# A decoder layer on eight cores: 64x64 tiles for the attention's small products, and the state branch's first half as sums on TensorE

## The chip, the cores and the metric

The kernel runs on the 8 cores of one Trainium2 chip. Each core computes 128 of the 256 token rows of one of four batch entries; two cores share an entry and exchange nothing. Each core has TensorE (matmuls and weight loads), VectorE, ScalarE, GpSimd and SyncE, which here only issues DMAs. The metric is the device time of the slowest core in microseconds. The profile is that of one execution, on core 4.

## The reference

One layer with the norm behind each of its three parts (B = 4, L = 256, D = 256, all f32):

```python
x = layernorm(x + attn(x))              # 16 heads of 16, a delta rule:
    # S_t = S_{t-1} + k_t (beta_t (v_t - S_{t-1}^T k_t))^T ;  o_t = S_t^T q_t
x = layernorm(x + ssm(ctx, z=x))        # 256 channels, 16 states each:
    # u = silu(conv(in_proj ctx)); delta = softplus(dt_proj dt_lo + b); A = -exp(A_log)
    # state_t = state_{t-1} exp(delta_t A) + delta_t u_t B_t ;  y_t = sum_n state_t C_t
    # y = (y + D u) * silu(x)
x = layernorm(x + experts(x))           # 2 shared, 16 routed, top 4 by a sigmoid score
```

## The kernel before, in words

**Attention.** It is computed over all 256 steps in 16 chunks of 16 steps. Channels lie on partitions, so a half of the channels (128) holds 8 heads of 16. The products of one head are 16 wide. `products` packs `HT` heads into one tile of `TP = HT * 16` rows and columns, block diagonal, and issues `NT = 128 / TP` such tiles on the array's diagonal for each half and chunk. With `HT = 2` that is four 32x32 tiles. Every f32 matmul shows in the trace as two records and two weight loads, so one call of `products` is 8 matmul records. To make the block-diagonal weights, ScalarE (`tile_k`, `tile_t`, `tile_u`, `tile_s`, the copies in `P`) and VectorE (`UW`, `GQ`) write one masked copy for each of the `HT` heads of a tile.

The steps on TensorE are P0 to P3 (k with k and q inside a chunk), then UW, GQ and H (over halves of the chunks), the recurrence S1 to S14 (one chunk after the other, TensorE and ScalarE in turn), base and O. Between P and UW, VectorE solves the triangular systems (`solve0` to `solve2`). Behind O come `ms` (mean square), `on`, `wo` and the first norm.

**State branch.** `rows` gives B, C and the low-rank dt; B and C go through memory (`scr_x`) and come back broadcast to all partitions (`bc_b`, `bc_c`). `softplus` (ScalarE, then GpSimd) gives `delta`. Eight rounds of two states follow, each over 256 steps: decays on ScalarE, inputs `delta*u*B` on GpSimd, a scan and the product with C on VectorE, and the sum over states on TensorE (`sum_states`). The states live in a ring of four buffers, so GpSimd waits for the sum four rounds back (`s_summed`). A core needs y only for its own 128 steps; on a core with the first half, B's first 128 columns are zeroed by `is_second` and its context is placed in the last 128 steps.

**Order.** All queues are written by a planner (`Plan.play`) when the program is made: it gives each operation a duration and its inputs, counts a stop of `FETCH` after every `BLOCK` records of TensorE, and takes at each step the operation that can start first; of several, the one with the longest way to the end. Every engine then runs its list in order. `FILL` puts matmuls on zeros (128x512, bf16) ahead of some TensorE steps, 38 of them ahead of the first UW and 9 ahead of `wo`. SyncE loads `b1`, `b2` and `w2` behind the broadcasts.

Of the kernel before, what the change touches and what calls it, by code (L numbers as in the profile page):

```python
# [14 lines left out]
F32 = mybir.dt.float32  # L15
# [33 lines left out]
HT = 2  # L49
# [11 lines left out]
NH = 4  # L61
NBC = 4
BCS = DS // NBC


WIDTHS = dict(ident=P, blk=P, eye16=C, mask_p=C, bias=6, head_mask=HT, head_minus=HT, head_eye=HT * C, convw=2 * DC, convb=2,
              dtb=2, alog=2 * DS, dskip=2, onorm=1, own=2)
# [5 lines left out]
RTD = 96  # L73

# [101 lines left out]
def attention(op, eye, conv):  # L176

    k = op("pe", "k", 0, 1.9, takes=["k"], ins=8)
# [9 lines left out]
    tile_k = op("act", "tile_k", 0, 1.3, [kn])  # L188
# [9 lines left out]
    for w in range(4):  # L198
        p = op("pe", f"P{w}", 0, 1.1, [p, qn], takes=[f"P{w}"], ins=64)
        d = op("dve", f"P{w}", 0, .55, [p, d, beta])  # L200
        a = op("act", f"P{w}", 0, .8, [d, a], frees=[f"P{w}"])
# [3 lines left out]
    tile_t = op("act", "tile_t", 0, 1.3, [s])  # L205
# [9 lines left out]
    for c in range(2):  # L215
        uw.append(parts(f"UW{c}", PARTS, .5, [tile_t, a, vt, *uw], [f"UW{c}"], 16))
    for c in range(2):
        w_.append(op("dve", f"UW{c}", 0, .7, [uw[c], *w_]))
        u_.append(op("act", f"UW{c}", 0, .4, [w_[c], *u_], frees=[f"UW{c}"]))
        p = parts(f"GQ{c}", PARTS, .55, [w_[c], *gq], [f"GQ{c}"], 16)  # L220
        gq.append(op("dve", f"GQ{c}", 0, 1.3, [p], frees=[f"GQ{c}"]))
        h_.append(parts(f"H{c}", PARTS, .6, [u_[c], *h_], [f"H{c}"], 16))
    tile_u = op("act", "tile_u", 0, 1.3, [u_[1]])
    s = op("act", "H0", 0, .2, [h_[0]])
    tile_s, base, o = [], [], []
    for c in range(1, NREC + 1):
        p = op("pe", f"S{c}", 0, .35, [s, gq[c // CH], h_[c // CH]], ins=16)
        s = op("act", f"S{c}", 0, .2, [p], frees=[f"H{c // CH}"] * (c in (CH - 1, NREC)))
        if c in (CH - 1, NREC):
            tile_s.append(op("act", f"tile_s{c // CH}", 0, .85, [s, h_[c // CH]]))  # L230
    for c in range(4):
        base.append(parts(f"base{c}", PARTS // 2, .6, [tile_u, *base], ["O"] * (c == 0), 16))
    for c in range(2):
        o.append(parts(f"O{c}", PARTS, .6, [base[3], tile_s[c], gq[1], *o], [], 16))
# [10 lines left out]
def work():  # L245
# [7 lines left out]
    rows = op("pe", "rows", 0, 1.0, [u], takes=["xdbl"], ins=2)  # L253
    dtlo = op("act", "rows", 0, 1.0, [rows, tables], frees=["xdbl"])
    kept = op("sp", "rows", 0, .3, [dtlo], lag=2.3)
    bcs = [op("sp", "bc", j, .9, [kept], lag=3.5) for j in range(NBC)]
    op("sp", "weights", 0, 5.0, bcs)
    dt = op("pe", "dt", 0, 1.0, [dtlo], takes=["dt"], ins=2)
    dt = op("act", "dt", 0, 4.0, [dt], frees=["dt"])
    du = op("pool", "dt", 0, 5.0, [dt])  # L260
    zero = op("dve", "zero", 0, .2)
    decay, add, scan, dbu, sums = None, {}, {}, {}, {}
    for i in range(NIT):
        decay = op("act", "decay", i, 1.7, [du, zero, scan.get(i - 2), decay])
        on_pool = i in POOL_DBU
        dbu[i] = op("pool" if on_pool else "dve", "dbu", i, 2.5 if on_pool else 1.1, [du, bcs[NS * i // BCS], sums.get(i - NH), dbu.get(i - 1)])
        scan[i] = op("dve", "scan", i, 2.35, [decay, dbu[i]])
        add[i] = op("dve", "add", i, .65, [scan[i]])
        sums[i] = op("pe", "sum", i, 1.0, [add[i], sums.get(i - 1)], takes=["ysum"] * (i == 0), ins=4)
# [38 lines left out]
def decoder_layer(nc, xk_d, ctx_d, const_d, qvb_d, xproj_d, dtproj_d, late_d, router_d, b1_d, b2_d, w1_d, w2_d, out_d):  # L308
    turns, order = PLAN.turns, PLAN.order
    scr_x = nc.dram_tensor("scr_x", (2 * DS, L), F32).ap()  # L310

    with ExitStack() as ctx:
# [12 lines left out]
        xk = sb("xk", [P, KT, 2 * L])  # L325
        cx = sb("cx", [P, L + DI])
        const = sb("const", [P, C_ALL])
        qvb = sb("qvb", [P, KT, 3 * D])
        xproj = sb("xproj", [P, 2, RTD + DR])
        dtproj = sb("dtproj", [P, DI])  # L330
        late = sb("late", [P, KT, 2 * D + NE])
        router = sb("router", [P, NE * NE + NE])
        b1 = sb("b1", [P, F])
        b2 = sb("b2", [NX, D])
        w1 = sb("w1", [P, KT, F])
        w2 = sb("w2", [P, FT, D])
# [10 lines left out]
        bc_b = sb("bc_b", [P, DS, L])  # L347
        bc_c = sb("bc_c", [P, DS, OWN])
        decay = [sb(f"decay{i}", [P, NS, 2, L]) for i in range(2)]
        hst_all = sb("hst_all", [P, NH, NS, 2, L])  # L350
# [35 lines left out]

        hst = [hst_all[:, i, :, :, :] for i in range(NH)]

# [10 lines left out]
        hid = flat(bc_b[:, :, :])[:, 0:F]  # L399
        hT = flat(hst_all[:, :, :, :, :])[:, 0:FT * OWN].rearrange("p (f t) -> p f t", f=FT)  # L400
# [9 lines left out]
        convb, dtb, dskip, onorm = col("convb"), col("dtb"), col("dskip"), col("onorm")  # L410
# [24 lines left out]
        s_scan, s_hc, s_summed, s_y = sem("s_scan"), sem("s_hc"), sem("s_summed"), sem("s_y")  # L435
# [15 lines left out]
        def state_inputs(engine, i):  # L451
            h = hst[i % NH]
            return engine.tensor_tensor(h, du[:, :, :].unsqueeze(1).broadcast_to([P, NS, 2, L]),  # L453
                                        bc_b[:, NS * i:NS * i + NS, :].unsqueeze(2).broadcast_to([P, NS, 2, L]), ALU.mult)

# [3 lines left out]
        def _(sp):  # L459
            sp.dma_start(xk[:, :, :], xk_d.rearrange("(k p) n -> p k n", p=P)).then_inc(s_xk, 16)  # L460
            sp.dma_start(const[:, :], const_d).then_inc(s_const, 16)
            sp.dma_start(qvb[:, :, :], qvb_d.rearrange("(k p) n -> p k n", p=P)).then_inc(s_qvb, 16)
            sp.dma_start(router[:, :], router_d).then_inc(s_router, 16)
# [5 lines left out]
            def keep_rows():  # L469
                sp.wait_ge(s_rows, 2)  # L470
                sp.dma_start(scr_x, rows[:, :]).then_inc(s_kept, 16)

            def spread_rows(j):
# [4 lines left out]
                sp.dma_start(bc_c[:, n:n + BCS, :], scr_x[DS + n:DS + n + BCS, L - OWN:L].partition_broadcast(P)).then_inc(s_bc_c[j], 16)  # L478
# [21 lines left out]
        def _(pool):  # L500
# [8 lines left out]
            def softplus():  # L509
# [4 lines left out]
                link(pool.tensor_tensor(flat(delta[:, :, :]), flat(delta[:, :, :]), sp_l[:, :], ALU.add))  # L514
                pool.wait_ge(s_u, 1)
                pool.tensor_tensor(du[:, :, :], delta[:, :, :], u[:, :, :], ALU.mult).then_inc(s_du, 1)
# [8 lines left out]
            def inputs(i):  # L525

                if i == min(POOL_DBU):
                    pool.wait_ge(s_du, 1)
                pool.wait_ge(s_bc_b[NS * i // BCS], 16)
                if i >= NH:  # L530
                    pool.wait_ge(s_summed, i - NH + 1)
                state_inputs(pool, i).then_inc(s_dbu, 1)

            link(pool.memset(half_power[:, :], -0.5))
            for name, which in order["pool"]:
# [4 lines left out]
                elif name == "fin":  # L540
                    rstd(2, 1)
                elif name == "dt":
# [5 lines left out]
        def _(pe):  # L548
# [17 lines left out]
            def state_rows():  # L566
# [4 lines left out]
                for e in range(2):  # L571
                    mm = pe.matmul(o[0:RTD + DR, 0:L], xproj[:, e, :], u[:, e, :], start=(e == 0), stop=(e == 1))
                filled("xdbl", mm)

            def dt_all():
                pe.wait_ge(s_dtproj, 16)
                pe.wait_ge(s_dtlo, 1)
                o = fill("dt")
                for e in range(2):
                    mm = pe.matmul(o[:, L * e:L * e + L], dtproj[RTD:RTD + DR, P * e:P * e + P], dtlo[RTD:RTD + DR, :], start=True, stop=True)  # L580
                filled("dt", mm)

            def sum_states(i):
# [3 lines left out]
                if i == 0:  # L587
                    pe.wait_ge(s_const, 16)
# [799 lines left out]
```

## Time and profile before

| | us |
|---|---|
| median of 3 runs | 163.34 (163.22 to 164.02) |
| the profiled execution | 162.17 |
| its span, first to last instruction, core 4 | 160.4 |
| TensorE busy, matmul / weight load | 112.0 / 76.8 (2055 records each) |
| VectorE busy | 81.7 |
| ScalarE busy | 51.5 |
| GpSimd busy | 33.1 |
| the chain that ended last: TensorE / "issue" / VectorE | 42% / 25% / 17% |
| the line of the small products (L607) in that chain | 15% |

The span is cut in 40 equal slices of 4.01 us; a digit is a busy share in tenths, or the granted TensorE clock in tenths of 2.4 GHz. "Issue" is time in which an engine waited for nothing that the profile shows. L607 is the line in `products` that issues all small matmuls.

### The profile page before, as it was taken

The page shows a single profiled execution, that of the slowest core. Times are in us where ns is not written, and L with a number is a line of the kernel's source. Part 1 is how long each engine was busy: PE and PEld are TensorE (multiplying, and loading weights), DVE is VectorE, ACT ScalarE, POOL GpSimd, SP SyncE. Part 2 cuts the span into 40 slices and gives each one's busy share as a digit, 9 for nine tenths or more (in the row PEclk, how much of TensorE's full clock was granted, in tenths as well). Part 3 has the DMA queues.
Part 4 walks back from the last instruction along what each step waited for, and adds up shares of the span by engine and source line. Part 5 has one row for each costly group of instructions (what it writes and reads, how often), then busy time and mean ns, then how long its engine had stood idle before and what let it go on. Part 6 is the DMA issues. An engine that isn't in the chain of part 4 may idle for free.

```text
span 160.4 us, 4616 instructions; the slowest of 8 cores (157.0 to 160.4 us)
## 1 busy us (share of the span) xinstructions
PE 112.0 (70%) x2055; PEld 76.8 (48%) x2055; DVE 81.7 (51%) x140; ACT 51.5 (32%) x114; POOL 33.1 (21%) x23
## 2 busy tenths in 40 slices
PE   7949919999723104082666669826999999999970
PEld 2536618544523104061565656522574465778850
DVE  0282327999369932923084000999347468733111
ACT  3007973674473000057043412243302110211300
POOL 0000000005999800018000006950002100000001
PEclk9999985899985555555555555895699999999998
DMA  5999930009689998991000000000000000000000
GB/s 148 254 282 317 339 113 4 2 12 120 101 244 263 135 236 223 323 325 60 4 8 4 4 4 4 0 4 0 0 0 0 0 0 0 4 0 2 0 0 33
DMA packets 8654, 14.32 MB, mean 89 GB/s; under 512 B 641, under 2 KB 6331, under 8 KB 8507
## 3 DMA queue, kind: packets, MB, share of 16 engines
q1 hardware_dynamic: 8203, 13.66, 31.5%
q10 hardware_dynamic: 432, 0.38, 0.9%
q8 instruction: 16, 0.26, 0.7%
q14 instruction: 3, 0.02, 0.1%
HBM read 13.87 MB, written 0.16 MB: 87 GB/s over the span
## 4 chain that ended last, share of the span: by engine, by line
PE 42%; issue 25%; DVE 17%; POOL 6%; DMA 5%; ACT 2%; SPq 1%; POOLq 0%; DVEq 0%; ACTq 0%
PE bank L607 15%; PE bank L790 7%; PE bank L600 6%; DMA qvb<-in_qvb 5%; POOL hst_all L453 5%; PE bank L590 4%; PE bank L768 3%; DVE two L1116 2%; PE bank L622 2%; DVE hst_all L1077 1%; DVE two L1109 1%; PE bank L638 1%; PE bank L779 1%; DVE tt L1110 1%; PE bank L732 1%
## 5 line engine op out<-in xcount | busy, mean ns | idle before, releaser
L1077 DVE TENSOR_TENSOR_SCAN hst_all<-decay,hst_all 128x1024 f32<-128x1024 f32 x8 | 24.5, 3068 | 18.6 <-POOL hst_all L453 14.0
L453 POOL TENSOR_TENSOR hst_all<-du,bc_b 128x1024 f32<-128x1024 f32 x8 | 24.8, 3129 | 38.0 <-PE bank L590 37.9
L600 PE MATMUL bank<-zeros 128*128 128x512 bf16 x115 | 29.1, 408 | 1.2 <-DVE zeros L1262 1.2
L607 PE MATMUL bank<-vkp,tiles 32*32 32x32 f32 (+1 forms) x768 | 13.3, 215 | 13.5 <-issue 12.5
L600 PEld LDWEIGHTS bank<-zeros 128*128 128x128 bf16 x115 | 11.7, 103 | 15.4 <-issue 3.2
L607 PEld LDWEIGHTS bank<-vkp,tiles 32*32 32x32 f32 x768 | 11.8, 137 | 14.7 <-issue 13.1
L590 PE MATMUL bank<-hst_all,const 128*128 128x256 f32 x32 | 13.3, 565 | 4.7 <-DVE hst_all L1083 4.7
L879 ACT ACTIVATE decay<-delta,neg_a 128x255 f32<-128x255 f32 x32 | 13.4, 495 | 5.3 <-DVE hst_all L1077 4.0
L607 PE MATMUL bank<-k_uv,tiles 32*32 32x16 f32 x240 | 5.1, 210 | 13.8 <-issue 13.8
L590 PEld LDWEIGHTS bank<-hst_all,const 128*128 128x128 f32 x32 | 8.2, 275 | 8.1 <-DVE hst_all L1083 6.7
L768 PE MATMUL bank<-w,x3T 128*128 128x352 f32 x36 | 11.8, 464 | 0.0
L790 PE MATMUL bank<-w,hst_all 128*128 128x256 f32 (+1 forms) x50 | 11.6, 381 | 0.1
L607 PEld LDWEIGHTS bank<-k_uv,tiles 32*32 32x32 f32 x240 | 4.5, 150 | 14.1 <-issue 14.1
L522 POOL TENSOR_SCALAR ln_r<-ln_mv 128x1 f32<-128x1 f32 (+1 forms) x3 | 0.7, 222 | 48.5 <-DVEq L1040 48.5
L790 PEld LDWEIGHTS bank<-w,hst_all 128*128 128x128 f32 (+1 forms) x50 | 9.4, 190 | 2.1 <-ACT hst_all L994 0.4
L607 PE MATMUL bank<-qke,tiles 32*32 32x48 f32 (+1 forms) x496 | 7.6, 211 | 3.7 <-issue 3.7
L1083 DVE TENSOR_TENSOR hst_all<-hst_all,bc_c 128x512 f32<-128x512 f32 x8 | 9.1, 1154 | 0.4 <-DVE qke L1192 0.2
L607 PEld LDWEIGHTS bank<-qke,tiles 32*32 32x32 f32 x496 | 6.9, 125 | 4.9 <-issue 4.5
L622 PE MATMUL bank<-xk,qvb 128*128 128x256 f32 x24 | 7.6, 474 | 2.1 <-DMA qvb<-in_qvb 2.1
L512 POOL TENSOR_TENSOR sp_w<-sp_w,sp_z 128x512 f32<-128x512 f32 x1 | 1.3, 1266 | 37.2 <-ACT sp_w L868 37.2
L607 PE MATMUL bank<-v_silu,tiles 32*32 32x16 f32 x224 | 6.5, 213 | 3.4 <-issue 3.3
L994 ACT ACTIVATE hst_all<-bank 128x512 f32<-128x512 f32 (+1 forms) x7 | 3.9, 551 | 14.2 <-PE bank L779 13.8
(137 smaller groups left out, 138.4 us busy)
## 6 DMA issues: line engine op xcount, KB each, us to landing
w<-in_w SPq DMA_DIRECT2D x3, 1056.0 KB, 16.0
bc_b<-scr_x SPq DMA_DIRECT2D x4, 512.0 KB, 11.6
w<-in_w SPq DMA_DIRECT2D x1, 1664.0 KB, 24.0
b<-in_b SPq DMA_DIRECT2D x1, 1584.0 KB, 22.4
w<-in_w SPq DMA_DIRECT2D x1, 1536.0 KB, 29.2
bc_c<-scr_x SPq DMA_DIRECT2D x4, 256.0 KB, 12.4
qvb<-in_qvb SPq DMA_DIRECT2D x1, 768.0 KB, 8.7
late<-in_late SPq DMA_DIRECT2D x1, 528.0 KB, 10.6
```

Source lines behind the costliest of these rows:

```text
L453: return engine.tensor_tensor(h, du[:, :, :].unsqueeze(1).broadcast_to([P, NS, 2, L]), bc_b[:, NS * i:NS * i + NS, :].unsqueeze(2).broadca ...
L590: mm = pe.matmul(o[:, 0:2 * OWN].rearrange("p (e t) -> p e t", e=2), ident, hst[i % NH][:, n, :, L - OWN:L], start=(i == 0 and n == 0), st ...
L600: pe.matmul(bank[IDLE_BANK][:, 0:IDLE_N], zeros[:, 0:P], zeros[:, :], start=True, stop=True)
L607: mm = pe.matmul(o[r, at], w.rearrange("p g n -> p (g n)"), moving[r], start=start, stop=stop, skip_group_check=True)
L622: mm = pe.matmul(to, w, xT[:, kt, :], start=(kt == 0), stop=(kt == KT - 1))
L768: mm = pe.matmul(o[:, 0:FB], x3T[:, kt, :], w1[:, kt, FB * j:FB * j + FB], start=(kt == 0), stop=(kt == KT - 1))
L790: pe.matmul(o[:, 0:D], hT[r, f, :], w2[r, f, :], start=(f == 0), stop=False)
L879: act.activation(decay[i % 2][:, n, e, 1:L], delta[:, e, 1:L], ACT.Exp, scale=neg_a[:, e, NS * i + n:NS * i + n + 1]).then_inc(s_decay, 1)
L994: signal(act.activation(flat(hT[0:r, f_, :]), take(key)[0:r, 0:P * (f_.stop - f_.start)], ACT.Copy), s_hT, which + 1, key)
L1077: dve.tensor_tensor_scan(h, flat(decay[i % 2][:, :, :, :]), h, 0.0, ALU.mult, ALU.add).then_inc(s_scan, 1)
L1083: dve.tensor_tensor(h, h, bc_c[:, NS * i:NS * i + NS, :].unsqueeze(2).broadcast_to([P, NS, 2, OWN]), ALU.mult).then_inc(s_hc, 1)
L1116: note(dve.tensor_tensor(two[c][:, :].rearrange("p (s t r) -> p s t r", s=HC, t=HC), left[:, c, :, :].unsqueeze(2).broadcast_to([P, HC, HC ...
```

## The change

1. `HT` becomes 4: each small tile is 64x64 with four heads, and `products` issues two tiles instead of four. Each step that makes block-diagonal weights writes four masked copies instead of two.
2. The first 128 steps of the state branch are no longer scanned. The state at their end is a sum over steps, `sum_t exp(A * sum_{s>t} delta_s) * delta_t * u_t * B_t`. For it `u` is transposed (`u_columns`), `dt` is made with the steps on partitions, a matmul with a strict triangle (`tri`) gives the later sums of delta, eight 512-column matmuls (`exponents`) with diagonal matrices of A (`diag_a`, made by GpSimd in w2's place) give the exponents, ScalarE takes their exponentials, VectorE multiplies by `delta*u`, and 64 one-column matmuls (`carried`) sum over the steps. The result is put ahead of each scan (`first_states`). The scans, their inputs and decays cover 128 steps (129 with the start), all sixteen states have a place of their own, and `s_summed` is gone.
3. The bias of dt becomes a ninth row of the dt product, so softplus has two wide ScalarE instructions instead of four.
4. B's broadcast is half as long. `b1` shares its place with the inputs of the projections and is loaded behind `s_conv` and `s_v`; `w2` is loaded when all eight exponentials are made.
5. The planner has new durations and `BLOCK` 128 instead of 256, and the stages other than the state branch lose their lead of 20 in its choice between equals.

```diff
-HT = 2
+HT = 4
-BLOCK, FETCH = 256, 3.75
-SSM = ("decay", "dbu", "scan", "add", "sum", "bc")
-AHEAD = {"ssm": 0.0, "else": 20.0}
-POOL_DBU = range(0, NIT)
+BLOCK, FETCH = 128, 3.75
+SSM = ("decay", "dbu", "scan", "add", "sum", "bc", "X", "expX", "zmul", "st", "h0")
+AHEAD = {"ssm": 0.0, "else": 0.0}
...
-    tile_k = op("act", "tile_k", 0, 1.3, [kn])
+    tile_k = op("act", "tile_k", 0, .67 * HT, [kn])
...
+    for x in range(2 * NXQ):
+        q = op("pe", "X", x, .95, [cum, diag, ex.get(x - 3)], takes=[f"X{x}"], ins=2)
+        ex[x] = op("act", "expX", x, .62, [q, st.get(x - 2)], frees=[f"X{x}"])
+        zm[x] = op("dve", "zmul", x, .62, [ex[x], dut])
+        st[x] = op("pe", "st", x, 1.0, [zm[x], st.get(x - 1)], takes=["st"] * (x == 0), ins=16)
+    h0 = op("dve", "h0", 0, .2, [st[2 * NXQ - 1]], frees=["st"])
...
             def load_weights():
+                sp.wait_ge(s_conv, 1)
+                sp.wait_ge(s_v, 1)
                 sp.dma_start(b1[:, :], b1_d.partition_broadcast(P)).then_inc(s_b1, 16)
                 sp.dma_start(b2[:, :], b2_d).then_inc(s_b2, 16)
+                sp.wait_ge(s_ex, 2 * NXQ)
...
+            def diagonals(e):
+
+                if e == 0:
+                    pool.wait_ge(s_const, 16)
+                    pool.wait_ge(s_neg, 1)
+                pool.tensor_tensor(diag_a[:, e, :, :], ident.unsqueeze(1).broadcast_to([P, DS, P]),
+                                   neg_a[:, e, :].unsqueeze(2).broadcast_to([P, DS, P]), ALU.mult).then_inc(s_diag, 1)
...
+            def later_sums():
+
+                pe.wait_ge(s_tri, 16)
+                pe.wait_ge(s_delta, 1)
+                o = fill("cum")
+                for e in range(2):
+                    mm = pe.matmul(o[:, P * e:P * e + P], delta_t[:, P * e:P * e + P], tri[:, :], start=True, stop=True)
+                filled("cum", mm)
+
+            def exponents(x):
+
+                e, q = divmod(x, NXQ)
+                pe.wait_ge(s_diag, e + 1)
+                pe.wait_ge(s_cum, 1)
+                o = fill(f"X{x}")
+                filled(f"X{x}", pe.matmul(o[:, :], cum[:, e, :], diag_a[:, e, NQ * q:NQ * q + NQ, :], start=True, stop=True))
+
+            def carried(x):
...
+                pe.wait_ge(s_bt, 1)
+                pe.wait_ge(s_zx, x + 1)
+                for k in range(NQ):
+                    n = NQ * q + k
+                    mm = pe.matmul(o[:, 2 * n + e:2 * n + e + 1], z_x[x % 2][:, k, :], b_t[:, n:n + 1], start=True, stop=True)
...
+            def carried_decays(x):
+
+                if x >= 2:
+                    act.wait_ge(s_st, x - 1)
+                key = f"X{x}"
+                signal(act.activation(flat(z_x[x % 2][:, :, :]), take(key)[:, :], ACT.Exp), s_ex, x + 1, key)
...
+            def carried_inputs():
+                dve.wait_ge(s_delta, 1)
+                signal(dve.tensor_tensor(du_t[:, :], delta_t, take("uT")[:, 0:DI], ALU.mult), s_dut, 1, "uT")
+
+            def carried_products(x):
+                e = x // NXQ
+                dve.wait_ge(s_ex, x + 1)
+                z_ = z_x[x % 2][:, :, :]
+                dve.tensor_tensor(z_, z_, du_t[:, P * e:P * e + P].unsqueeze(1).broadcast_to([P, NQ, P]), ALU.mult).then_inc(s_zx, 1)
+
+            def first_states():
+                signal(dve.tensor_copy(hst_all[:, :, :, 0:1].rearrange("p n e o -> p (n e) o"), take("st")[:, 0:2 * DS].unsqueeze(2)),
+                       s_h0, 1, "st")
```

## Rows read from the trace of the kernel before

**Rows 1.** The head of the profile's page.

```profile
span 160.4 us, 4616 instructions; the slowest of 8 cores (157.0 to 160.4 us)
```

**Rows 2.** The page's 40 slices: TensorE's clock and DMA.

```profile
PEclk9999985899985555555555555895699999999998
...
DMA  5999930009689998991000000000000000000000
```

**Rows 3.** Waits for "issue" (total, times, longest); the chain from 42 to 103.

```profile
PE bank L607 <- issue: 33.3, 10, 9.3
...
50.92 1.93 PE bank L607 x93
...
62.16 1.92 PE bank L607 x123
...
82.85 2.15 PE bank L607 x124
...
86.55 0.42 PE bank L607 x15
```

**Rows 4.** Windows over L607: busy and count, matmul and weight load; clock, DMA, GB/s.

```profile
42.30:45.20 2.90, 2.81 (x226) 2.51 (x227) 1.00 0.72 228
50.90:52.90 2.00, 1.93 (x126) 1.82 (x125) 0.50 0.93 140
...
79.40:81.60 2.20, 2.15 (x127) 1.97 (x127) 0.50 0.03 7
...
101.30:102.70 1.40, 1.26 (x128) 1.16 (x128) 1.00 0.00 0
```

**Rows 5.** Timeline from 5 to 26: start, us, instruction [idle before it].

```profile
9.66 2.69 DVE L1056 SCALAR_TENSOR_TENSOR u<-bank,const,u 128x255 f32<-128x255 f32 x6
...
16.27 1.32 ACT L904 ACTIVATE tiles<-qke,const 128x512 f32<-128x512 f32 x2
...
17.77 2.01 PE L607 MATMUL bank<-qke,tiles 32*32 32x48 f32 x169
...
23.48 1.98 PE L607 MATMUL bank<-qke,tiles 32*32 32x48 f32 x87 [3.70 <-issue]
```

**Rows 6.** Timeline from 94 to 124.

```profile
94.69 0.20 ACT L935 ACTIVATE v_silu<-bank 128x32 f32<-128x32 f32 x1 [0.53 <-PE bank L607]
...
108.83 1.91 PE L724 MATMUL bank<-sq_k,const 128*128 128x512 f32 x2
...
112.06 2.08 PE L590 MATMUL bank<-hst_all,const 128*128 128x256 f32 x4 [1.31 <-DVE hst_all L1083]
...
112.25 0.75 DVE L1196 SCALAR_TENSOR_TENSOR sq_q<-sq_q,const,k_uv 128x512 f32<-128x512 f32 x1 [0.25 <-ACT k_uv L952]
...
116.38 1.89 PE L732 MATMUL bank<-late,sq_q 128*128 128x256 f32 x8
...
123.58 0.43 DVE L1220 TENSOR_TENSOR y<-y,z 128x256 f32<-128x256 f32 x1 [0.48 <-ACT z L982]
```

**Rows 7.** Scan and product with C (ns, least/median/most); VectorE and GpSimd in the timeline.

```profile
L1077 DVE TENSOR_TENSOR_SCAN hst_all<-decay,hst_all x8: 2259/2287/4423, 46.2 to 109.2; 128x1024 f32<-128x1024 f32 x8
...
L1083 DVE TENSOR_TENSOR hst_all<-hst_all,bc_c x8: 657/684/2592, 50.6 to 112.9; 128x512 f32<-128x512 f32 x8
...
43.94 0.69 DVE L1181 TENSOR_TENSOR tiles<-bank,const 128x512 f32<-128x512 f32 x1 [2.45 <-PE bank L607]
...
97.50 8.98 POOL L453 TENSOR_TENSOR hst_all<-du,bc_b 128x1024 f32<-128x1024 f32 x3 [21.84 <-PE bank L590]
```

**Rows 8.** Full-array products in the timeline; a window (busy by engine, clock, DMA).

```profile
13.29 1.10 PE L638 MATMUL bank<-sq_q,const 128*128 128x512 f32 x2
...
128.78 0.52 PEld L753 LDWEIGHTS bank<-late,x3T 128*128 128x128 f32 x4 [0.32 <-ACT x3T L985]
...
97.40:101.40 4.00, 4.00 (x29) 2.77 (x33) 1.44 (x1) 1.10 (x3) 3.90 (x2) 0.51 0.02 4
```

**Rows 9.** DMA issues: the second part of w2, size and us to landing.

```profile
w<-in_w SPq DMA_DIRECT2D x1, 1536.0 KB, 29.2
```

More of the change, by code:

```diff
@@ L176, in attention @@
 def attention(op, eye, conv):
+    records, pair = 2 * NT, .12
     k = op("pe", "k", 0, 1.9, takes=["k"], ins=8)
@@ L198, in attention @@
     for w in range(4):
-        p = op("pe", f"P{w}", 0, 1.1, [p, qn], takes=[f"P{w}"], ins=64)
+        p = op("pe", f"P{w}", 0, CH * pair, [p, qn], takes=[f"P{w}"], ins=CH * records)
         d = op("dve", f"P{w}", 0, .55, [p, d, beta])
-        a = op("act", f"P{w}", 0, .8, [d, a], frees=[f"P{w}"])
+        a = op("act", f"P{w}", 0, .3 + .32 * HT, [d, a], frees=[f"P{w}"])
     s = op("dve", "solve0", 0, 5.6, [d])
@@ L204, in attention @@
     s = op("dve", "solve2", 0, 1.5, [s, bt])
-    tile_t = op("act", "tile_t", 0, 1.3, [s])
+    tile_t = op("act", "tile_t", 0, .67 * HT, [s])
     uw, w_, u_, gq, h_ = [], [], [], [], []
@@ L346, in decoder_layer @@
         sp_l = sb("sp_l", [P, 2 * L])
[L347 to L350, printed above, removed]
+        bc = sb("bc", [P, 2, DS, OWN])
+        bc_b, bc_c = bc[:, 0, :, :], bc[:, 1, :, :]
+        decay = [sb(f"decay{i}", [P, NS, 2, SEG]) for i in range(2)]
+        hst_all = sb("hst_all", [P, DS, 2, SEG])
         y = sb("y", [P, 2, OWN])
@@ L385, in flat @@
             return t.rearrange(f"p {' '.join(names)} -> p ({' '.join(names)})")
-        hst = [hst_all[:, i, :, :, :] for i in range(NH)]
+        hst = [hst_all[:, NS * i:NS * i + NS, :, :] for i in range(NIT)]
+        delta_t = delta[:, 0:DI]
+        delta_own = delta[:, DI:2 * DI].rearrange("p (e t) -> p e t", e=2)
         def col(name):
@@ L541, in _ @@
                     rstd(2, 1)
+                elif name == "diag":
+                    diagonals(which)
                 elif name == "dt":
@@ L571, in state_rows, with u_columns @@
                 for e in range(2):
-                    mm = pe.matmul(o[0:RTD + DR, 0:L], xproj[:, e, :], u[:, e, :], start=(e == 0), stop=(e == 1))
+                    pe.matmul(o[0:RTD + DR, 0:L], xproj[:, e, :], u[:, e, :], start=(e == 0), stop=(e == 1))
+                for e in range(2):
+                    mm = pe.matmul(o[:, L:L + DS], u[:, e, 0:P], xproj[:, e, 0:DS], start=(e == 0), stop=(e == 1))
                 filled("xdbl", mm)
+            def u_columns():
+                pe.wait_ge(s_const, 16)
+                pe.wait_ge(s_u, 1)
+                o = fill("uT")
+                for e in range(2):
+                    mm = pe.transpose(o[:, P * e:P * e + P], u[:, e, 0:P], ident)
+                filled("uT", mm)
             def dt_all():
@@ L803, in _ @@
                     state_rows()
+                elif name == "uT":
+                    u_columns()
+                elif name == "cum":
+                    later_sums()
+                elif name == "X":
+                    exponents(which)
+                elif name == "st":
+                    carried(which)
                 elif name == "dt":
@@ L1267, in _ @@
                     conv()
-                elif name == "dbu":
-                    inputs(which)
+                elif name == "duT":
+                    carried_inputs()
+                elif name == "zmul":
+                    carried_products(which)
+                elif name == "h0":
+                    first_states()
                 elif name == "scan":
@@ L1364 @@
     shared = {k: np.ascontiguousarray(a) for k, a in shared.items()}
-    names = ("xk", "ctx", "const", "qvb", "xproj", "dtproj", "late", "router", "b1", "b2", "w1", "w2")
+    names = ("xk", "ctx", "const", "qvb", "xproj", "dtproj", "tri", "late", "router", "b1", "b2", "w1", "w2")
     in_maps = []
```

170 lines of the change are left out of this document (96 added, 74 removed).

## The prediction, made before the changed kernel ran

> **What bounds the kernel now.** The head of the page comes first: core 4 is the slowest, 160.4 us, and no core is below 157.0 [rows 1]. The execution took 162.17 us, so 1.8 us lie around the span; the median of the runs shown is 163.34, 1.2 us above this execution. The sums below are made against 160.4 and carried over with +1.8 and +1.2.
>
> Next the slices of the page [rows 2]: from slice 10 to slice 24 TensorE is half busy and its clock is at the 0.5 level (1.2 GHz), and DMA is full for the first half of that. The chain of waits says what sits there. Between 42.35 and the end of the attention's last products the chain is TensorE's, and it stops nine times on "issue", time in which the engine waited for no semaphore. With one stop of 3.70 us inside the P products the ten make 33.3 us, the longest 9.3; the nine are 29.6 [rows 3, 5]. The windows over the line of the small products show what lies between two stops: 126 or 127 matmuls with as many weight loads, about 256 instructions [rows 4]. With idle DMA one such block comes after 3.7 us (82.85 to 86.55) although it runs in 2.15; with DMA full after 11.2 (50.92 to 62.16) [rows 2, 3]. So the stretch is bound by the delivery of TensorE's own instructions, not by arithmetic. The Trainium skill, "Runtime: NRT & Kernel Launch", section Instruction fetch mechanics, says that code comes in blocks of 256 instructions, the next fetched while the current one runs, and calls the crossing "mostly hidden"; the trace agrees on the 256 and not on the hiding.
>
> I cut the span in four: **A** to 42.35, where the first UW product starts; **B** from there to the end of the O products at 102.5, 60.2 us; **C** from there to the product of y with silu(z), which ends at 124.0, 21.5 us; **D** from 124.0 to the end, 36.4 us [rows 4, 6]. D is experts and norm and is not edited; its price stays, if w2 is there.
>
> **A.** (1) With HT = 4 each call of `products` issues two tiles instead of four, so the four P steps issue 128 matmul records instead of 256. Before, 169 ran, then came a stop of 3.70 us, then 87 [rows 5]. 49 records and 128 stay under the 218 at which the first stop came, so the stop goes: 3.7 us off. (2) Added: `tile_k` and `tile_t` copy 128x512 four times instead of twice, 0.71 each [rows 5], 1.4 us more each. For `tile_k` a change of order helps: in the planner's costs the way behind `ssk` becomes 1.0+1.3+0.8+2.68 = 5.78 to P0, that behind `q` 5.6, so `ssk` now runs ahead of `q`, while TensorE waits for qvb. Then `kn` can follow the convolution at 12.4 [rows 5], `tile_k` takes ScalarE from 13.2 to 16.0, `qn` ends at 18.2, and P0 starts at 18.3 instead of 17.8. P costs 128 x 0.030 = 3.8 (price below) and ends at 22.1 instead of 25.5. (3) Added: two GpSimd products of 128x2048, `diag`, as soon as the constants are there (6.9). Three 128x1024 products took 8.98 us, partly beside scans [rows 7], 3.0 each; so the two, four times that width together, take some 12 us and lie beside the convolution, `kn` and `qn`. The convolution has slack until ScalarE takes it at 20.9. A VectorE product of two SBUF tensors, 128x512, rose from a median of 0.68 to 2.59 us beside GpSimd, but one of the same width that reads PSUM took 0.69 with GpSimd busy [rows 7]; `kn` and `qn` read one operand from PSUM. Nearest to the second: 0.5 us, ends 0 and 4. A ends at 42.35 - 3.4 + 0.5 + 1.4 = **40.9**; with the ends, 40 to 45.
>
> **B.** Small products. There were 1472 records, there are 736. Price of one at 32x32: 1.26 us/128 = 9.8 ns with 16 columns at full clock, 12.4 ns with 32; 15.3 to 16.9 ns at the 0.5 level [rows 4]. For 64x64 no row. Below: it stays at 9.8 to 16.9. Above: a full 128x128 load with 16 columns takes 0.52/4 = 130 ns at full clock [rows 8]; a 32x32 tile, four side by side, takes 4 x 9.8 = 39; a straight line gives about 70 ns to a 64x64 tile, two side by side, so 35 ns, and twice that at 0.5. I take 30: 736 x 0.030 = 22.1 us against 1472 x 0.016 = 23.6, **-1.5** (ends: -11 and +20). The Trainium skill, "TensorEngine Tiling (Array Packing)", section Instruction Overhead, gives each matmul some 60 cycles whatever its width below that; this would be about 12.5 ns for one of two tiles at full clock and make B some 10 us shorter. It stands below as the second rival.
>
> Stops. **-29.6**. Some 850 records are left in B, 6.6 blocks; at 30 ns a block runs 3.8 us, which covers the 3.7 of an unloaded delivery, and not the 11.2 of a loaded one. The b1 load (1.6 MB) now comes right behind 2 MB of broadcasts instead of 3, and w2 (3.2 MB) waits on SyncE until all eight exponentials are made, late in B. One or two blocks fall in that load and stop for 3 us or so each: **+5.0** (0 to 10). Behind the wait on SyncE only the output store is queued. w2's second part took 29.2 us from issue to landing in company of b1 [rows 9]; issued by 85 it is there by 114 even so, ahead of the experts.
>
> State branch on TensorE. Each of eight X is a product over 512 columns, two records: such a pair was busy for 1.10 us at full clock with its overlap [rows 8]; I take 0.9 net and 1.8 at the 0.5 level. Each of eight `st` has 8 records of 128x128 with one column: 8 x 0.130 = 1.0, twice that at 0.5. With two thirds of B at full clock: 8 x 1.2 = **+9.6** and 8 x 1.25 = **+10.0**, running sums and transposes **+0.5**. Four sums of states lay in B at 2.0 us each, as the 2.08 of a later one [rows 6], now some 1.45: **-2.2**. B becomes 60.2 - 29.6 + 5.0 - 1.5 + 9.6 + 10.0 + 0.5 - 2.2 = **52.0**.
>
> Why two thirds at full clock: it fell to 0.5 in slices 11 and 12, over a long stop, and stayed there through short bursts with stops, and rose after eight sums of 128x128 run without a gap between 97.4 and 101.4 [rows 2, 4, 8]. X and `st` bring such work into the stretch, and the longest gaps go.
>
> State branch off TensorE: GpSimd's softplus part stays at 128x512; the 128x1024 scan inputs become 128x512, 1.1 to 2.2 each; scans halve from 2.28 to about 1.2, and the product with C stays 0.68 [rows 7]. Eight pairs are 15 us of VectorE behind `h0`, hidden under the attention as long as `h0` comes 20 us ahead of the gate product. ScalarE's eight exponentials, as wide as a `tile_k` copy at 0.71, and the 32 decays, half as wide as before, lie beside TensorE. The four-slot ring of states, whose `s_summed` held GpSimd for 21.84 us in one wait [rows 7], is gone: that wait had put the last scans behind O, and part C paid for it.
>
> **C.** `ms` started at 108.83, 6.3 us behind O of which its square needs 1.2, since TensorE's queue held a sum that waited for VectorE; and Wo started at 116.38 although `on` was done at 113.0, since a sum and the nine fill products of `FILL` stood ahead of it [rows 6]. Together 5.1 + 3.4 = 8.5 us of cover for the state branch. With the states earlier I take 6.0 of it off, as some sums will still stand there: 21.5 - 6.0 = **15.5** (13 to 21.5).
>
> **Sum**: 40.9 + 52.0 + 15.5 + 36.4 = 144.8 us of span; + 1.8 = 146.6; + 1.2 = **147.8 us**.
>
> **Rivals.**
> *Clock stays at 1.2 GHz, slower (chance 0.10).* Small products at 0.050, 36.8; X and `st` 14.4 + 16; sums as before: B = 60.2 - 29.6 + 3 + 13.2 + 14.4 + 16 = 77 and the time 40.9 + 77 + 15.5 + 36.4 + 3.0 = 173. For: 0.50 held over slices 12 to 24, even where DMA was idle and small products ran in six tenths of the time [rows 2, 4]. Against: the rise at 101.4. It decides from B = 67.6 on (160.4 - 92.8), six tenths of the way from 52 to 77.
> *Small tiles cost no more than before (0.17).* At 15 ns B loses another 11: B = 41, time 137. For: at the 0.5 level mostly 32 and mostly 16 columns cost much the same, 15.3 and 16.9 ns [rows 4], so part of the price does not go with size. Against: from a 32x32 tile to the full array one record's price rises from 39 to 130. Then the serial chain S1 to S14, one step in 0.73 us at best [rows 6], is what remains: 10 us, so B cannot fall far below 38.
> *The state branch becomes the end (0.16).* X and `st` alternate over TensorE, ScalarE and VectorE through two z buffers, and each sits in TensorE's queue among small products, at places that the planner's costs set. If `h0` comes at 97 instead of before 88, then 15 us of scans, 2 of the last sum, 1.5 to the gate and 36.4 give 152 of span and a time of 155. With each `zmul` at 2.6 beside GpSimd [rows 7], 13 us more on the chain, this is within reach.
> *A loses instead of gaining (0.04).* `diag` holds `kn`, `qn` and the P products back by 4 us: 152.
>
> **Chances.** Forecast 0.53, own range 142 to 155. Range: from 139 (part of the second rival) to 158 (third), leaving out the slow-clock case and the fastest part of the cheap tiles. A difference under 0.5%, 0.8 us, is about what a measurement can't tell from none; the cases at and above 162.5 are the slow clock with part of the third: faster 0.86, same 0.03, slower 0.11.
>
> **What would show it.** A right: no stop inside P, the first solve product near 24 instead of 27. B right: stops add up to under 8 us; 128 small records take 3.5 to 4 us; granted clock above 0.8 between 45 and 90; O ends near 93 and the gate product near 108.5. Cheap tiles: 128 records in about 2 us, with stops back at 1.5 each. State branch: the last sum runs after ln, and VectorE waits for `st` ahead of the first scan. C right: `ms` within 2 us of O. The prediction is wrong if the code still stops every block, if the clock stays at 0.5, or if the order puts X and `st` ahead of the recurrence steps so that attention waits for the state branch.

## The result, and the profile after

| | before | after |
|---|---|---|
| median | 163.28 us (161.37 to 164.02) | 180.08 us (178.47 to 181.62) |
| ratio, with 95% interval | | 1.104 (1.089 to 1.119) |
| profiled execution | 162.17 us, span 160.4 | 181.62 us, span 179.8 |

The change makes the kernel a tenth slower; 147.8 us were forecast, inside a range that ended at 158. The medians are of all executions, while the ratios leave out disturbed ones, those with cores at a lower clock than their neighbours or more than 1.5% above the fastest, as the profiled execution after is (181.62 us), and three of the experiments below had too few others and carry no ratio.

The head of the page after and its slices, the slowest core (7), against [rows 1, 2]:

```profile
span 179.8 us, 3150 instructions; the slowest of 8 cores (172.7 to 179.8 us)
...
PEclk9979969999555555555555555559956999999998
DMA  5899900069810000000000039800000000000000
```

The clock is at the 0.5 level (1.2 GHz) from slice 10 to slice 26 (4.5 us each, 45 to 121), which is all of B, and near it once more in slices 29 and 30, where TensorE waits. Before, it was half busy at that level and stopped for code; now it does not stop. The windows over all engines, in columns of PE, PEld, DVE, ACT and POOL busy (count), then clock, DMA share and GB/s:

```profile
58.00:80.00 22.00, 22.00 (x211) 15.69 (x209) 5.86 (x10) 6.30 (x15) 0.00 (x0) 0.50 0.00 1
80.00:100.00 20.00, 20.00 (x190) 15.36 (x192) 2.08 (x3) 4.57 (x13) 0.00 (x0) 0.50 0.01 2
```

42.0 us of 42.0 us busy, with no DMA beside them: TensorE has become the bound, at half its clock. The windows over the line of the small products (L682 now, L607 before; matmul, then weight load) give their price, against [rows 4]:

```profile
21.60:27.20 5.60, 5.48 (x128) 5.39 (x128) 0.70 0.16 65
52.10:58.30 6.20, 6.14 (x112) 6.03 (x112) 0.50 0.01 3
112.00:117.10 5.10, 5.01 (x92) 4.90 (x92) 0.50 0.84 273
```

6.14/112 = 55 ns and 5.01/92 = 54 ns at 0.50, where a 32x32 record took 15 to 17; 43 ns at the mixed 0.70 of the P products. The chain (start, us, what) shows the rest of TensorE's work standing in one line between them. L646 is an exponent product X (two records of 512 columns), L656 the one-column products `st`, L637 the running sums, L667 a sum of states, L675 fill products:

```profile
0.73 6.50 DMA early<-in_xk
...
45.19 5.81 PE bank L682 x112
51.00 1.15 PE bank L637 x4
...
58.24 2.00 PE bank L646 x2
...
67.20 1.79 PE bank L656 x8
...
111.99 5.02 PE bank L682 x92
117.01 2.00 PE bank L667 x4
...
122.72 1.28 ACT L1043
124.01 1.28 ACT L969
...
133.67 4.91 PE bank L667 x12
138.57 5.61 PE bank L675 x26
144.19 0.23 PE bank L814 x2
```

From 45.19 to 119.01 the chain is TensorE's without a break. Then it leaves TensorE: `h0`, from the last `st`, is made at 112 (timeline; in brackets the idle time before and what ended it), the decays stand behind `ms` on ScalarE and behind two table loads (L1043, for the silu to come, and L969, back to the exponential), then VectorE scans, and three sums end at 138.6. Only then do the 26 fill products ahead of the transpose of y (L814) run. They hold it until 144.2, although the gate product is ready at 139.8:

```profile
112.03 0.21 DVE L1171 COPY hst_all<-bank 128x32 f32<-128x32 f32 x1 [6.48 <-PE bank L656]
...
138.41 5.77 PE L675 MATMUL bank<-zeros 128*128 128x512 bf16 x26
139.37 0.43 DVE L1322 TENSOR_TENSOR y<-y,z 128x256 f32<-128x256 f32 x1
```

The four parts of the prediction, in us of span:

| part | before | forecast | after | overshoot |
|---|---|---|---|---|
| A, to the first UW product | 42.35 | 40.9 | 45.2 | 4.3 |
| B, to the end of O | 60.2 | 52.0 | 71.8 | 19.8 |
| C, to the gate product | 21.5 | 15.5 | 22.8 | 7.3 |
| D, to the end | 36.4 | 36.4 | 40.0 | 3.6 |

B ends at 117.0. On the chain it is 736 small products at 55 ns on the mean = 40.7 (forecast 22.1), eight X at 1.96 = 15.7 (9.6), eight `st` at 1.79 = 14.3 (10.0) and running sums 1.15 (0.5); that is all of the 71.8. There is no stop for code (5.0 forecast) and no sum of states (four at 1.45 forecast): the first one, at 117.01, is part C's.

The table is of core 7. On the other seven cores of this execution B took 70.0 to 71.3 us, so its length is the kernel's; A ended between 39.8 and 43.3, so some 2 of A's 4.3 us are this core's. The overshoots add up to 35.0 us of span and the time is 32.3 above the forecast, since the forecast put the median 1.2 above the profiled execution and it lies 1.5 below.

### The profile page after: what moved, and what is told of

It is laid out like the page before. It is cut to its first block, busy times and chain, and to the rows that moved or that the text cites. A ratio compares the mean times of both kernels' runs of the same rounds, so it can differ in the third digit from the quotient of the medians.

```text
span 179.8 us, 3150 instructions; the slowest of 8 cores (172.7 to 179.8 us)
## 1 busy us (share of the span) xinstructions
PE 159.5 (89%) x1283; PEld 116.5 (65%) x1283; DVE 72.0 (40%) x155; ACT 63.2 (35%) x141; POOL 26.1 (15%) x25
## 4 chain that ended last, share of the span: by engine, by line
PE 65%; DVE 19%; ACT 7%; DMA 4%; issue 3%; POOL 1%; POOLq 0%; DVEq 0%; ACTq 0%
PE bank L682 26%; PE bank L646 9%; PE bank L656 8%; PE bank L865 6%; PE bank L675 4%; PE bank L667 4%; DMA early<-in_xk 4%; PE bank L843 3%; DVE two L1218 2%; PE bank L697 2%; DVE u L1153 1%; ACT tiles L994 1%; DVE hst_all L1179 1%; DVE two L1211 1%; ACT tiles L975 1%
## 5 line engine op out<-in xcount | busy, mean ns | idle before, releaser
L675 PE MATMUL bank<-zeros 128*128 128x512 bf16 x115 | 28.5, 402 | 1.2 <-DVE zeros L1364 1.2
L682 PEld LDWEIGHTS bank<-vkp,tiles 64*64 64x64 f32 x384 | 21.3, 219 | 7.3 <-ACT tiles L975 4.1
L682 PE MATMUL bank<-vkp,tiles 64*64 64x32 f32 (+1 forms) x384 | 22.2, 280 | 3.6 <-ACT tiles L975 3.6
L675 PEld LDWEIGHTS bank<-zeros 128*128 128x128 bf16 x115 | 11.6, 102 | 14.7 <-issue 2.2
L646 PE MATMUL bank<-w,cum 128*128 128x512 f32 x16 | 16.5, 1136 | 0.0
L667 PE MATMUL bank<-hst_all,const 128*128 128x256 f32 x32 | 10.9, 498 | 5.0 <-DVE hst_all L1185 5.0
L656 PE MATMUL bank<-b_t,z_x 128*128 128x1 f32 x64 | 14.9, 354 | 0.0
L656 PEld LDWEIGHTS bank<-b_t,z_x 128*128 128x128 f32 x64 | 14.2, 327 | 0.4
L682 PE MATMUL bank<-qke,tiles 64*64 64x48 f32 (+1 forms) x248 | 12.2, 263 | 1.9 <-DVE qke L1258 1.9
L682 PEld LDWEIGHTS bank<-qke,tiles 64*64 64x64 f32 x248 | 11.9, 199 | 2.4 <-issue 2.4
L667 PEld LDWEIGHTS bank<-hst_all,const 128*128 128x128 f32 x32 | 7.7, 255 | 8.2 <-DVE hst_all L1185 6.2
L682 PEld LDWEIGHTS bank<-v_silu,tiles 64*64 64x64 f32 x112 | 7.4, 218 | 7.6 <-issue 7.5
L969 ACT ACTIVATE decay<-delta,neg_a 128x128 f32<-128x128 f32 x32 | 10.0, 389 | 5.8 <-DVE hst_all L1179 5.6
L1179 DVE TENSOR_TENSOR_SCAN hst_all<-decay,hst_all 128x516 f32<-128x516 f32 x8 | 9.7, 1227 | 5.4 <-ACT decay L969 4.9
L565 POOL TENSOR_TENSOR hst_all<-du,bc 128x512 f32<-128x512 f32 x8 | 9.8, 1266 | 0.1
```

The source lines that it names most:

```text
L565: pool.tensor_tensor(hst[i][:, :, :, 1:SEG], du[:, :, :].unsqueeze(1).broadcast_to([P, NS, 2, OWN]), bc_b[:, NS * i:NS * i + NS, :].unsque ...
L646: filled(f"X{x}", pe.matmul(o[:, :], cum[:, e, :], diag_a[:, e, NQ * q:NQ * q + NQ, :], start=True, stop=True))
L656: mm = pe.matmul(o[:, 2 * n + e:2 * n + e + 1], z_x[x % 2][:, k, :], b_t[:, n:n + 1], start=True, stop=True)
L667: mm = pe.matmul(o[:, 0:2 * OWN].rearrange("p (e t) -> p e t", e=2), ident, hst[i][:, n, :, 1:SEG], start=(i == 0 and n == 0), stop=(i == ...
L675: pe.matmul(bank[IDLE_BANK][:, 0:IDLE_N], zeros[:, 0:P], zeros[:, :], start=True, stop=True)
L682: mm = pe.matmul(o[r, at], w.rearrange("p g n -> p (g n)"), moving[r], start=start, stop=stop, skip_group_check=True)
```

## Experiments

**Which part costs it.** First each part alone. The state branch alone, with 32x32 tiles:

```diff
-HT = 4
+HT = 2
```

> The changed kernel with 32x32 tiles (HT = 2) again, all of the new state branch kept. Theory 1: small products cost some 16 ns a record again, but their stops come back, partly hidden under the exponents and one-column products; B = 60 - 8 + 31 less some 15 us of hidden stops = 65 to 72, time 172 to 182. If the tiles of 64 were the loss and the state branch a gain, the time is below 163.

Measured: 175.69 us (173.62 to 176.48), ratio 1.067 (1.057 to 1.077). Its chain:

```profile
43.77 1.20 PE bank L637 x4
44.96 9.31 PE bank L675 x32
...
55.56 1.45 PE bank L682 x119
```

The order put the running sums ahead of the first UW product, and the 38 fill products that belong to UW behind them, so that they no longer filled a wait but made one: UW began at 55.6, where it was 45.2 with the whole change. The state branch was tried once more with the fill moved ahead of the running sums:

```diff
-HT = 4
+HT = 2
-FILL = {... ("UW0", 0): 38, ...}
+FILL = {... ("cum", 0): 38, ...}
```

> The changed kernel with 32x32 tiles (HT = 2), the 38 fill products ahead of the running sums instead of ahead of UW. In the run with HT = 2 alone, the running sums stood ahead of UW in TensorE's queue and the fill behind them, so UW started at 55.6 instead of 44. Expected: 11 us less than that run's 175.7, so 163 to 166, equal to the kernel before; what remains of the state branch is then neither gain nor loss because its 30 us lie in the place of stops. If it stays above 170, the state branch costs by itself.

Measured: 168.77 us (167.41 to 170.66), ratio 1.035 (1.027 to 1.042). Half of the other run's loss, some 5 us by the two ratios, was the place of the fill; the branch on TensorE by itself costs 3.5%, where the expectation had it free (163 to 166). TensorE's stops on "issue" add up to 16.7 us in this run, against 33.3 before: X and `st` run where some of the stops were.

The larger tiles alone, in the kernel before. A first build of this had no room in SBUF; here xk, cx, qvb and b1 share a buffer as in the changed kernel, gT takes the place of the rows, and the planner has the attention's new durations:

```diff
-HT = 2
+HT = 4
...
-        b1 = sb("b1", [P, F])
+        b1 = early[:, :]
...
+                sp.wait_ge(s_conv, 1)
+                sp.wait_ge(s_v, 1)
```

> The kernel before with 64x64 tiles (HT = 4, the attention's new durations, the inputs of the projections and b1 in one place as in the changed kernel), old state branch. Theory 1, 64x64 records at the 0.5 level are the main loss (52 ns each, 38 us in B): with eight sums beside them B is 50 or more and, with 4 us more of ScalarE copies, the time is 158 to 166. Theory 2, the state branch's products on TensorE are the loss (30 us in B): 64x64 tiles alone take most of the 29.6 us of stops away and pay 14 of it back, time 145 to 155.

Measured: 157.68 us (155.55 to 160.72), ratio 0.959 (0.953 to 0.964). One part of the change is a gain. Its chain through the attention:

```profile
44.76 10.98 PE bank L611 x222
55.75 2.48 issue
65.14 2.15 issue
67.29 10.85 PE bank L611 x194
...
82.74 2.30 DVE hst_all L1081
...
99.19 3.78 PE bank L594 x8
102.96 3.53 PE bank L611 x64
106.49 2.00 PE bank L594 x4
```

The stops on "issue" shrink from nine with 29.6 us [rows 3] to two with 4.6, just as the step "stops" said (+5.0). But O ends at 106.5, B takes 61.7 us and is no shorter than before. Up to 78.1 it is 544 small products at 53 ns and the two stops, 33.4 us together. Then the old state branch holds it: from 80.3 the chain is GpSimd's and VectorE's, whose scans of 256 steps (L1081) each take 2.3 us, and the last 64 small products of O stand in TensorE's queue behind two sums (L594) that wait for them until 99.2; the recurrence, beside it, ends at 96.4. In return seven of the eight sums are done at 103.0, and the gain is in C (14.6 us against 21.5).

The two parts alone multiply to 0.959 x 1.035 = 0.99; together they give 1.10. With 32x32 tiles X and `st` came partly in place of stops, of which 16.7 of 33.3 us were left; with 64x64 tiles only 4.6 are left to come in place of, so that their 30 us add to the stretch almost in full. That this is the whole of the difference is not shown.

**Is it the clock?** Denser work on TensorE: three fill products of 128x512 ahead of each of 39 groups of small products (the first one keeps its 38), on top of the change.

```diff
+for _c in range(2):
+    for _n in ("UW", "GQ", "H", "O"):
+        for _i in range(PARTS):
+            FILL.setdefault((f"{_n}{_c}", _i), 3)
+for _c in range(4):
+    for _i in range(PARTS // 2):
+        FILL[f"base{_c}", _i] = 3
```

> The changed kernel with three products on zeros (128x512, bf16) ahead of each quarter of UW, GQ, H, base and O: 115 more, 25 us at full clock. Theory clock: the loss in B comes from the 0.5 level; dense work brings the clock back to 1.0, a 64x64 record falls from 52 to 26-30 ns and the exponents from 2.0 to 1.0, so B = 19 + 8 + 8 + 2 + 25 = 62 against 72 and the time falls by about 10. Theory size: a record costs 52 ns whatever the clock; then the time rises by the 25 us of the added products.

Measured: 197.13 us (182.01 to 207.6), no ratio. The granted clock rose (mean 0.750 to 0.859 on the slowest core, 6, and to 0.970 on core 3, whose span is 175.5). The profiled core saw both levels with the same instructions:

```profile
47.20 1.00 PE bank L690 x16
...
69.27 0.57 PE bank L690 x16
69.85 1.05 PE bank L654 x2
...
78.63 0.98 PE bank L664 x8
```

At 0.50 the sixteen small products (L690) took 62 ns each, at 1.00 36 ns; X (L654) took 1.05 instead of 2.00 and `st` (L664) 0.98 instead of 1.79. So the forecast's prices were those of the full clock. The expectation had 10 us less than the change; but the 117 more fill products cost as much as that clock gives back: the fastest execution, with 0.95 or more on all cores, took 182.01 us. With one fill product in place of three:

```diff
-            FILL.setdefault((f"{_n}{_c}", _i), 3)
+            FILL.setdefault((f"{_n}{_c}", _i), 1)
```

> The changed kernel with one product on zeros ahead of each quarter of UW, GQ, H, base and O instead of three: 39 more, 8.4 us at full clock. With three the clock of an undisturbed core was 1.0 through all of B, a 64x64 record cost 36 ns and an exponent 1.0. If one is enough to keep the clock, B = 26.5 + 8 + 8 + 2 + 8.4 = 53 and the time 160; if it isn't, the clock stays at 0.5 and the time is 180 + 39 x 0.43 = 190 or more.

Measured: 205.65 us (204.03 to 207.6), no ratio. On the profiled core the clock stayed at 0.50 through B, and X still takes 2.00 (slices, then chain). In 28 of the 32 spans (four executions of eight cores) the mean clock was 0.72 to 0.75; in four it was 0.84 to 0.85, and those took 177 to 181 us, so that one product can raise the clock. The 39 products at 0.43 us would be 17 of the 25.6 us more; the rest was not looked into.

```profile
PEclk9999799995555555555555555555797599999998
```

```profile
67.70 2.00 PE bank L654 x2
```

**What the carried state costs.** The changed kernel without X, its exponential, `zmul` and `st`: the state after the first 128 steps is left out and taken as zero.

```diff
-    for x in range(2 * NXQ):
+    for x in range(0):
...
-                sp.wait_ge(s_ex, 2 * NXQ)
+                sp.wait_ge(s_diag, 2)
+                sp.wait_ge(s_cum, 1)
...
+                dve.memset(hst_all[:, :, :, 0:1].rearrange("p n e o -> p (n e) o"), 0.0).then_inc(s_h0, 1)
```

> The changed kernel without the eight exponents, their exponentials, products and the 64 one-column products; the state starts at zero, so the first 128 steps are left out of the state branch. 64x64 tiles and the halved scans stay. TensorE's queue loses 16 + 14.4 = 30 us at the 0.5 level. Theory 1: since TensorE is the bound in all of B, all 30 go: time 180 - 30 = 150. If another chain (S1 to S14 through ScalarE, 14 x 0.75, and the VectorE tiles) takes over, 155 to 160.

Measured: 148.09 us (146.97 to 150.71), ratio 0.908 (0.902 to 0.915). The sixteen pieces are worth 32.0 us, against 15.7 + 14.3 = 30.0 in the table of B. The two windows over its small products, at either clock:

```profile
15.00:30.00 15.00, 3.94 (x128) 3.84 (x128) 1.00 0.49 169
57.50:75.00 17.50, 17.45 (x322) 17.34 (x322) 0.50 0.02 5
```

3.94/128 = 31 ns at full clock, where the forecast took 30, and 17.45/322 = 54 ns at 0.50. Even with nothing but small products between 57.5 and 75, TensorE busy all of the time, the clock stays at 0.50.

**What the order costs.** Without the 26 fill products ahead of yT:

```diff
-FILL = {... ("yT", 0): 26, ...}
+FILL = {...}
```

> The changed kernel without the 26 products on zeros ahead of yT. In the changed kernel they start when the last sum of states ends (138.4) and end at 144.2, 4.2 us after the gate product (139.8), as the state branch now ends last. Expected: 4 us less, 176. Against it: if the clock falls to 0.5 behind this, the experts pay: up to 5 us more there.

Measured: 178.41 us (177.08 to 179.33), ratio 1.090 (1.081 to 1.098), whose interval overlaps that of the change: 1.7 us come back by the medians. In the profile the transpose now starts 0.15 us behind the gate product:

```profile
138.65 0.42 DVE L1322 TENSOR_TENSOR y<-y,z 128x256 f32<-128x256 f32 x1
...
139.22 0.41 PE L814 MATMUL bank<-const,y 128*128 128x128 f32 x2 [1.36 <-DVE y L1322]
```

D takes 175.2 - 139.1 = 36.1 us there, so the fill was all of D's 3.6. And the changed kernel with a planner that is told the durations of the half clock, and with the 38 fill products ahead of the running sums:

```diff
-FILL = {... ("UW0", 0): 38, ...}
+FILL = {... ("cum", 0): 38, ...}
-    records, pair = 2 * NT, .12
+    records, pair = 2 * NT, .21
...
-        q = op("pe", "X", x, .95, ...
+        q = op("pe", "X", x, 1.95, ...
...
-        st[x] = op("pe", "st", x, 1.0, ...
+        st[x] = op("pe", "st", x, 1.8, ...
...
-        sums[i] = op("pe", "sum", i, 1.0, ...
+        sums[i] = op("pe", "sum", i, 2.0, ...
```

> The changed kernel with the durations of TensorE's 0.5 level in the planner (0.21 us for a pair of small calls instead of 0.12, 1.95 for an exponent, 1.8 for the one-column products, 2.0 for a sum) and the 38 fill products ahead of the running sums; no arithmetic is changed. Theory order: the state branch ends last because the order was written for a clock twice as fast; a right order hides more, 170 or less. Theory price: TensorE has 72 us of work in B whatever its order and the state branch's tail stays: 176 to 182.

Measured: 169.78 us (167.81 to 175.76) beside 162.38 of before, no ratio; the comparison is rough, but 10 us below the change. Its chain:

```profile
47.41 1.06 PE bank L646 x2
48.47 1.05 PE bank L682 x32
49.52 0.98 PE bank L656 x8
...
56.68 1.83 issue
...
66.34 2.00 PE bank L646 x2
...
102.99 2.00 PE bank L667 x4
```

X and `st` come earlier, while the clock is still full: 1.00 from 44.0 to 56.7. It is at 0.50 from 62 on, behind a stop of 1.83 us for code. The 183 small products, four X and two `st` up to that stop took 12.0 us and at the prices of the half clock would take 183 x 0.055 + 4 x 1.96 + 2 x 1.79 = 21.5, an estimate. In the changed kernel TensorE stood waiting for 2.3 to 3.6 us ahead of the first UW product on every core, and the clock was down to 0.50 when the 112 products behind it were done; here the fill reaches to 0.5 us before UW. B takes 67.2 us instead of 71.8, with two sums of states and the stop in it, `h0` is made at 96.9 instead of 112.0, and C takes 17.0 us instead of 22.8. So both count: the clock gives some 9.5 us at the start of B, the earlier `h0` 5.8 in C. Which of the two edits kept the clock up was not tried. The same durations in the kernel before with larger tiles:

```diff
-    records, pair = 2 * NT, .12
+    records, pair = 2 * NT, .21
...
-        sums[i] = op("pe", "sum", i, 1.0, ...
+        sums[i] = op("pe", "sum", i, 2.0, ...
```

> The run with 64x64 tiles alone (e5), with those durations in the planner. In e5 VectorE's scans and GpSimd's inputs for the last three rounds ran from 80 to 98 on the chain. If the order was the cause, 152 to 156; if not, 157 to 160 as e5.

Measured: 155.98 us (155.13 to 156.71), ratio 0.961 (0.954 to 0.968), no different from 0.959.

**What makes the stops long.** In the kernel before, the load of the experts' weights waits until the attention's UW and GQ products are done:

```diff
+                sp.wait_ge(s_gq, 2 * (HT + 1))
```

> The kernel before with b1, b2 and w2 loaded behind the last GQ tile instead of behind the broadcasts; nothing else. Stops are TensorE's code on its way through loaded DMA: the stops of 9.32, 4.53 and 3.18 us fall towards the 1.3 to 1.7 of an idle DMA, 8 to 12 us less, time 151 to 155, unless the weights then come too late for the experts. If the stops had another cause, they stay and the time is 163.

Measured: 161.47 us (160.65 to 162.76), ratio 0.996 (0.992 to 1.001). The waits of TensorE, and its chain:

```profile
PE bank L608 <- issue: 33.0, 10, 8.1
```

```profile
46.39 6.37 issue
...
54.69 1.64 issue
...
58.25 1.78 issue
...
73.89 8.14 issue
```

The expectation, 151 to 155, missed. There are ten stops with 33.0 us in all, as before (33.3). With the DMA idle (a share of 0.02 from 54 to 60) they are 1.6 and 1.8; the one of 6.4 has a DMA share of 0.95 beside it, and the long one of 8.1 stands where the load has gone to (68 to 92). The stops follow the transfer: moving it moves them and saves none of them. With the larger tiles and the same wait:

```diff
-HT = 2
+HT = 4
+                sp.wait_ge(s_gq, 2 * (HT + 1))
```

> The run with 64x64 tiles alone (e5), with that late load. In e5 two stops of 2.48 and 2.15 us are left in B. At 52 ns a block of 128 runs 6.7 us and hides a loaded delivery but for these, so at most 4 us: 153 to 157.

Measured: 151.26 us (149.95 to 154.53), ratio 0.929 (0.919 to 0.939), the best of all. Its chain:

```profile
45.35 27.93 PE bank L612 x544
...
98.12 1.99 PE bank L612 x64
100.11 1.06 PE bank L595 x4
```

544 small products of 51 ns each in one piece, at a clock of 0.53, with no stop: a block of 128 records now runs 6.5 us, longer than the next one needs to arrive here, beside a DMA share of 0.43 (0.70 in the same stretch of the run with two stops). B is 54.8 us. Its last 64 small products ran at a clock of 0.97 and took 1.99 us, 31 ns each, instead of 3.53, and the sum behind them 1.06 instead of 2.00. With the 4.6 us of stops that makes 7.1 us; the medians are 6.4 apart, where the expectation allowed 4.

## Why the prediction was wrong

The step that failed is in part B: "With two thirds of B at full clock". The profile after has no slice of B above 0.5. Three terms of the sum hang on it: small products 22.1 (measured 40.7), X 9.6 (15.7), `st` 10.0 (14.3), together 29.0 us too low. The stops that did not come (5.0) and the four sums of states that ran behind O (5.8) give some of it back; that and 1.6 us of small terms make the 19.8 of the table. One of the three was low even by the forecast's own clock: the small products were priced at 30 ns, the full clock's price, over the whole of B, and with a third of them at twice that they would have been 29.4. The argument was that X and `st` bring dense full-array work and that the longest gaps go. Both happened, and the clock did not rise: 42 of 42 us busy at 0.50. Why it stays there is open; the runs show only what raised it. That the prices at full clock were near is shown by the run with three fill products (X 1.05 for 0.9, `st` 0.98 for 1.0) and by the window at 1.00 of the run without the carried state (31 ns for 30). The first rival, "clock stays at 1.2 GHz", had exactly this mechanism, B = 77 and 173 us, with a chance of 0.10: it was the right case, 5 us too high in B and 7 too low in time, since A, C and D were each too short. It was weighed too lightly. The thirteen slices at 0.5 of before, 12 to 24 [rows 2] (not from slice 10, as the prediction first reads them), spoke for it, and against them stood one rise at 101.4 [rows 8].

**Stops**, -29.6 + 5.0: right in kind, and by itself near in size (4.6 in the tiles-alone run); in the changed kernel none was left. There a block of 128 small products runs 128 x 55 ns = 7 us, and the DMA engines were idle from 54 to 103, as w2 waited for the exponentials; how much each did was not tried. Small products and stops trade with each other: a slower block hides more of the next one's delivery. In the sum this trade was left out.

**C**, 15.5: the forecast had `h0` by 88 at the latest; it came at 112. This is the third rival (the state branch is the end), and it came together with the first one, since X and `st` at half clock stand in one queue with the attention. The two were priced apart, 173 and 155, and that the one brings the other was not seen. Of the two table loads ahead of the decays, the second, 1.28 us, was not in the sum.

**D**, 36.4: the fill products ahead of yT, which cover a wait where they stand before, stand here behind the last sum and lengthen the path; yT starts 144.19 - 139.80 = 4.4 us behind the gate product's end, where it was 0.7 before. That is all of D's 3.6, and without them D is 36.1. Fill in the wrong place also cost some 5 us in the state-alone run.

**A**, 40.9: the stop inside P went, as said, and `diag` held nobody back: its two products took 7.18 us together from 8.97 on (12 estimated), and VectorE's convolution, which reads PSUM and lay beside them, took 1.00 + 2.68 us, as before (1.00 + 2.69). What was missed shows in the first projection, before and after:

```profile
5.53 2.08 PE L622 MATMUL bank<-xk 128*128 128x256 f32 x8 [0.33 <-DMA xk<-in_xk]
...
7.27 2.98 PE L697 MATMUL bank<-early 128*128 128x256 f32 x8 [2.25 <-DMA early<-in_xk]
```

It waited 2.25 us for xk and began 1.7 late, and with the context's projection behind it took 4.6 us instead of 2.9, at a granted clock of 0.63 instead of 1.00. So the convolution began 3.3 us late, and P, at 21.6, as much behind its forecast of 18.3. On this core P then cost 5.5 us at a clock of 0.70 instead of 3.8; on the seven others it took 3.95, 31 ns a record, as forecast. Over the eight cores the median of A's end is 42.2 before and 42.7 after. Why xk lands later on some cores was not tried.

**Rival "small tiles cost no more"**: refuted; 51 to 55 ns at 0.50 and 31 to 36 at full clock, where a 32x32 tile took 15 to 17 and 10. The estimate of about 12.5 ns, from the 60 cycles of the Trainium skill, "TensorEngine Tiling (Array Packing)", section Instruction Overhead, did not hold for these fp32 products with their weight loads. The straight line from 32x32 to the full array, 35 ns, was the better guide.

That the order is part of the loss is supported by the run with the half clock's durations and the moved fill (about 10 of 17 us, without a ratio). In its profile the larger part of that is again the clock, at 1.00 for the first 12 us of B.

## What to carry to other kernels

Price each TensorE instruction at the clock that the stretch has now, and forecast a higher clock only as a rival; here the stretch at 0.5 was the surest thing in the trace. Before moving work to an engine, add up its busy time in the stretch with the stops taken out: 40.7 + 15.7 + 14.3 us in a stretch of 60 leaves no cover, and what was parallel on VectorE and ScalarE becomes serial. When a change has two parts, run each alone: here one gave 4% (7% with a later weight load) and the other took 3.5%, and together they lost 10%.

## What the runs showed of the hardware

TensorE kept busy for 42.0 of 42.0 us with 64x64 fp32 tiles, 512-column fp32 products and one-column products stayed at a granted 0.50. Three bf16 products of 128x512 ahead of each group of small products brought the mean clock of a core from 0.75 to 0.79 up to 0.82 to 0.99; one brought it to 0.84 or 0.85 in four of 32 spans and left the others at 0.72 to 0.75.

One product of a 128x128 fp32 tile with a single column still takes 0.98/8 = 0.12 us at full clock and 1.79/8 = 0.22 at half.

The stops for code move with the bulk transfer (the longest 9.3 us in [rows 3], 8.1 where the load was moved to, 1.6 to 1.8 with it gone). With 256 instructions of matmul and load that run 128 x 51 ns = 6.5 us none was left at a DMA share of 0.43, and two, of 2.5 and 2.2 us, at 0.70.
